# One more wait on GpSimd ahead of the last four weight chunks' low parts

## What was changed

One line is added to GpSimd's program, between the padding of the last three experts' rows and the low parts of the last four early chunks (one chunk in each of four steps): GpSimd now waits for the semaphore `t_back`, which VectorE raises when it has written `back`.

```diff
             for e in range(SP_PADS, E):
                 pad(pool, e, st_pad_pool)
+            pool.wait_ge(t_back, 1)
             for i in range(NT + 1, len(STEP_CH)):
                 low_parts(i)
```

## The program it belongs to

```python
probs = softmax(xf @ gate_w)                      # xf: 1024 x 256, eight experts
w, idx = top_k(probs, 2)
w = w / w.sum(axis=-1, keepdims=True)
comb = zeros((n, 8)).at[arange(n)[:, None], idx].add(w)
for e in range(8):
    y = silu_mul(xf @ expert_gate_up[e]) @ expert_down[e]
    out = out + comb[:, e:e + 1] * y
return out + silu_mul(x @ base_gate_up) @ base_down
```

## Baseline

| | before |
|---|---|
| median of 3 executions | 256.27 us (256.19 to 256.45) |
| profiled execution | 255.76 us, of which the traced span 254.1 us |
| TensorE busy | 223.8 us (88% of the span) |
| VectorE, ScalarE, GpSimd busy | 142.8, 105.3, 133.4 us |
| TensorE busy in the 15.80 us from 102.70 to 118.50 | 9.91 us, at a granted clock of 0.78 |
| TensorE busy in the 124.00 us from 130.00 on | 119.67 us, at a granted clock of 1.00 |
| TensorE idle ahead of the transpose at 129.07 us (released by a load of `x_in`) | 2.65 us |

### One profiled run, no edit

The page is one execution under the profiler, slowest core; times in us unless marked ns, Lnnn a source line. Parts: engine busy times, 40 slices in busy tenths (PEclk is TensorE's granted clock), DMA queues, the critical chain, the costliest instruction groups (busy, mean ns, idle before and its releaser), DMA issues.

```text
span 254.1 us, 5173 instructions
## 1 busy us (share of the span) xinstructions
PE 223.8 (88%) x1380; PEld 195.8 (77%) x1381; DVE 142.8 (56%) x401; ACT 105.3 (41%) x190; POOL 133.4 (52%) x106
## 2 busy tenths in 40 slices
PE   0678999999978869199869999999999999999993
PEld 0557989888877558178768988988988898898882
DVE  1387788989878596973513333433423423333775
ACT  2376645456432634207423343343343344334320
POOL 3129764766657857804300799999980000077710
PEclk9979999999999998959999999999999999999999
DMA  5853583322354747000731144343111111144641
GB/s 185 332 166 112 154 288 131 125 81 102 128 168 138 238 144 240 30 23 21 268 110 59 42 144 144 126 154 132 41 62 62 41 58 56 51 144 145 184 128 62
DMA packets 21484, 31.89 MB, mean 125 GB/s; under 512 B 2688, under 2 KB 17408, under 8 KB 21472
## 3 DMA queue, kind: packets, MB, share of 16 engines
q1 hardware_dynamic: 18496, 22.43, 27.2%
q0 software_dynamic: 2976, 9.31, 11.0%
HBM read 22.43 MB, written 9.31 MB: 125 GB/s over the span
## 4 chain that ended last, share of the span: by engine, by line
PE 78%; DVE 10%; DMA 7%; issue 2%; ACT 1%; SPq 1%; DVEq 0%
PE ps_up L888 40%; PE ps_dn L888 25%; PE ps_at L877 7%; DMA x_in<-rows_in 4%; PE ps_xT L877 3%; DVE reach_s L790 3%; DMA raw<-in_ctx_dram 3%; DVE gap L683 1%; DVE xres L842 1%; PE ps_x L877 1%; PE ps_rt L938 1%; PE ps_up L900 1%; ACT hid L478 1%; PE ps_at L900 1%; DVE hid L737 1%
## 5 line engine op out<-in xcount | busy, mean ns | idle before, releaser
L357 POOL TENSOR_TENSOR w_lo<-raw,w_hi 128x1024 fp32r<-128x1024 f32 x27 | 64.6, 2404 | 24.7 <-DVE xn L629 12.8
L569 DVE TENSOR_TENSOR aT_lo<-ps_at,aT_hi 128x512 fp32r<-128x512 f32 (+1 forms) x39 | 31.2, 799 | 42.5 <-ACT aT_hi L442 41.8
L888 PE MATMUL ps_up<-w_lo,xT_hi 128*128 (+1 forms) x156 | 53.2, 423 | 2.1 <-DVE w_lo L569 2.0
L888 PE MATMUL ps_up<-w_hi,xT_hi 128*128 (+1 forms) x156 | 49.9, 402 | 0.0
L888 PE MATMUL ps_up<-w_hi,xT_lo 128*128 (+1 forms) x156 | 49.9, 402 | 0.0
L737 DVE TENSOR_TENSOR hid<-hid,ps_up 128x512 f32<-128x512 f32 x31 | 21.3, 687 | 40.3 <-PE ps_up L888 39.0
L442 ACT ACTIVATE aT_hi<-ps_at 128x512 fp32r<-128x512 f32 (+1 forms) x39 | 26.8, 687 | 30.6 <-PE ps_at L877 30.6
L888 PE MATMUL ps_dn<-w_lo,aT_hi 128*128 128x256 f32 (+1 forms) x188 | 32.4, 302 | 6.1 <-DVE xres L742 5.4
L888 PEld LDWEIGHTS ps_up<-w_hi,xT_hi 128*128 128x128 f32 x156 | 30.3, 194 | 6.9
L888 PEld LDWEIGHTS ps_up<-w_hi,xT_lo 128*128 128x128 f32 x156 | 30.1, 193 | 6.8 <-DVE xT_lo L569 0.2
L431 POOL DMA_INDIRECT raw<-rows_done,back x16 | 15.5, 968 | 37.1 <-DMA rows_done<-y_out 32.5
(11 more groups left out here) (118 smaller groups left out, 240.5 us busy)
## 6 DMA issues: line engine op xcount, KB each, us to landing
raw<-_ffn_expert_gate_up_dram SPq DMA_DIRECT2D x10, 512.0 KB, 3.7
x_in<-rows_in SPq DMA_DIRECT2D x31, 128.0 KB, 2.0
raw<-_ffn_expert_gate_up_dram POOLq DMA_DIRECT2D x6, 512.0 KB, 3.8
rows_done<-y_out SPq DMA_DIRECT2D x23, 128.0 KB, 1.7
raw<-n_L_ffn_expert_down_dram SPq DMA_DIRECT2D x5, 512.0 KB, 3.6
raw<-n_L_ffn_expert_down_dram POOLq DMA_DIRECT2D x3, 512.0 KB, 3.9
raw<-in_ctx_dram SPq DMA_DIRECT2D x1, 1024.0 KB, 6.6
raw<-_L_ffn_base_gate_up_dram SPq DMA_DIRECT2D x2, 512.0 KB, 8.1
```

Of the source, the lines that this page charges most:

```text
L357: g.tensor_tensor(w_lo[:, w:w + CH], raw[:, (h % RAW) * CH:(h % RAW + 1) * CH], w_hi[:, w:w + CH], ALU.subtract).then_inc(w_los, 1)
L569: v.tensor_tensor(out, src, hi, ALU.subtract).then_inc(done, 1)
L888: last = m(dst, lhs(k)[a], rhs(k)[b], start=(n == 0 and k == 0), stop=(n == len(parts) - 1 and k == ks - 1))
```

## Timing with the edit

Change in run time: -3.2%.

The changed kernel took 247.9 us in the median of four executions (246.11 to 249.59 us), the kernel before 256.23 us beside it (255.03 to 256.45 us). The ratio is 0.9684, with a 95% interval of 0.9624 to 0.9744: faster by about 3%. Measured a second time, the same changed kernel took 247.65 us (247.06 to 247.83 us), beside 255.79 us for the kernel before. Ratios leave out executions that ran over 1.5% above the fastest of their kernel, so a ratio can differ a little from the quotient of two medians. The profiled execution took 246.89 us, with a span of 245.3 us instead of 254.1 us.

What follows compares the result with a forecast made beforehand. The prediction took TensorE to be bound by VectorE where the change acts. 5.39 us of waiting and 3.40 us of clock (8.8 us), with some 0.2 us of overlap, made about 9.0 us: 247.4 us, 246.3 to 249.4 us in 8 of 10 cases.

Steps and rivals of the forecast that it cites:

- 5.4 us of waiting: TensorE's idle time until the sum of the second shared tile freed its product buffer: all 5.39 us would go.
- 3.4 us of clock: TensorE's work from 108.13 to 114.87 us, slowed after the wait: 6.74 us would become 3.34 us, 3.40 us back.
- 0.2 us of overlap: Back-to-back products of TensorE overlap once the wait is gone: some 0.2 us more gained.
- The held instruction: VectorE's table instruction ahead of the second shared tile's sum, held while GpSimd works: 7.51 us should become about 0.3 us.
- What was added: GpSimd's low parts start near 105.5 us instead of 99.93 us, and four of them end near 115 us.
- The first routed row block: This row block, no longer hidden, may cost up to 0.4 us.
- The wait for a row block behind the weight loads: A later wait of 2.65 us that should only move along.
- The way to a slower time: If GpSimd does not hold VectorE, low parts and weight loads slip about 5 us: about 259 us; chance of slower 0.04.

## Review

### Why the prediction was right, and where it was wrong

**The main cause of the outcome** is a hold of VectorE by GpSimd. While GpSimd made three low parts of weights, both inputs in SBUF, a small instruction of VectorE's table program, also with both inputs in SBUF, stood still until they were done: 7.51 us for one that takes 0.33 us by itself. Behind it in VectorE's program stood the sum that TensorE needed to go on, and TensorE waited 5.39 us for it. The change puts GpSimd's low parts behind the tables, so the hold falls away: the instruction took 0.33 us, and the wait of 5.39 us is gone. Two runs show that this is the cause and that the order is only a means to it: with the operands of the caught instructions moved to PSUM, the memory that TensorE's products go to, and GpSimd's low parts at their old place in its program, the kernel took 248.13 us instead of 255.32 us; with the new wait added to that, the ratio to the kernel before moved only from 0.9674 to 0.9661, so the new wait had nothing left to gain that these runs can show (the intervals reach about 1% to either side).

**The time** was forecast as 247.4 us, 246.3 to 249.4 us; measured were 247.9 us and, a second time, 247.65 us. Beside the kernel before that is a gain of 8.3 and 8.1 us, where 9.0 us had been added up.

**The gain on TensorE's path** was forecast as 5.4 us of waiting, 3.4 us of clock and 0.2 us of overlap, 9.0 us together. Between matched instructions of TensorE in the two traces, 5.62 us were gained across the wait (with the overlap) and 3.39 us behind it, 9.01 us together. The sum held.

**The share put down to the clock was mis-sized.** The prediction said that 3.4 us were lost because TensorE's clock fell after the idle time (the granted clock was 0.53 from 108 to 115 us, that is, nearly all of it at the lower level of 1.2 GHz). The trace of the kernel before shows about 2.3 us of clock: from the second group of products behind the wait on, TensorE took 5.05 us, where the changed kernel took 2.79 us. The other 1.1 us were a second effect of the hold: that second group started 1.69 us after the first instead of 0.56 us, since VectorE had the rest of the tables to do before it wrote the low part that these products need. With 25 products that nobody uses put into TensorE's idle time, the clock stayed at 1.00 there, but the kernel took 254.37 us beside 255.79 us, a gain that is not clear of noise, and TensorE waited 1.69 us for VectorE. As the change takes away both effects, the sum did not suffer.

**The held instruction was drawn too narrowly.** The prediction read the hold as one between two engines that work on operands in SBUF, and took one instruction, the one with 184 elements, as the one that is held. That instruction was caught in one trace only. With six results moved to PSUM, a scale-and-add with a single SBUF input was caught, for 6.95 us; with the unused products in TensorE's idle time, it was a difference of two rows of 23 numbers, for 7.51 us. In each of these traces the instruction of the kind (two inputs in SBUF, or this scale-and-add) that came as GpSimd began was caught, so mending a part of them gained nothing (ratio 0.997, interval 0.9914 to 1.0026). Not every instruction that reads SBUF is held: in the kernel before, MAX8 at 88.72 us took 0.17 us and FIND_INDEX8 at 89.11 us 0.16 us, both while GpSimd made a low part. The Trainium skill, page "SBUF — State Buffer", section "Who interferes with whom", says that a VectorE instruction with two SBUF inputs contends with a GpSimd instruction that reads SBUF, and that one with at most one SBUF input, outside VectorE's modes with two ports, does not; it counts `tensor_scalar` among those that can enter such a mode. The traces agree: under the low parts, the product for the way back took 2.42 us from SBUF alone and 0.29 us with one input in PSUM, and the scale-and-add 6.95 us and 0.17 us. In which mode the scale-and-add ran, no run here shows.

**What was added cost little, as forecast, with one exception.** The low parts began at 104.18 us (forecast: near 105.5 us) and ended at 113.63 us (near 115 us). The first routed row block cost TensorE 0.3 us (up to 0.4 us). The wait for a row block behind the weight loads moved along and stayed at 2.62 us (2.65 us before). Not foreseen was that the clock fell behind this wait: 5.08 us for work that took 3.35 us a tile earlier. The kernel before showed a clock of 1.00 there, but one of 0.57 near 94 us, where the changed kernel was at 1.00; in these two traces 1.58 us gained and 1.69 us lost in this way nearly cancel. That is luck, as the forecast had a term for neither.

**The way to a slower time** (the table stays where it is, since GpSimd is not what holds VectorE) did not come: the instruction fell from 7.51 to 0.33 us.

**How far GpSimd has to wait** was not asked in the prediction. With a wait that ends one table earlier the kernel took 249.47 us, beside 247.65 us with the full wait: three instructions of the way back were held for 2.06 to 2.42 us each and TensorE waited 4.00 us, but its waits for row blocks fell from 3.5 to 0.8 us.

### What to carry to other kernels

Where a small VectorE instruction in a trace is many times longer than its like and ends when a GpSimd instruction on SBUF ends, suspect that GpSimd holds it, as it did here, and look at what stands behind it in VectorE's program. Either keep GpSimd's SBUF work out of the stretch in which VectorE's chain is on the critical path, or give each VectorE instruction there one PSUM input; here both gave the same 3%. Mending a part of the chain was of no use here, as the next instruction of the kind was caught.

### What the runs showed that had not been expected

- A held instruction may have to wait for more than one GpSimd instruction. Three low parts of about 2.4 us each, back to back, held one VectorE instruction for 7.51 us in two traces and for 6.95 us in another; with the wait that ends one table earlier, each of three VectorE instructions was held by a single low part (2.31, 2.42 and 2.06 us). What decides this was not tried.
- By their recorded starts the held instruction can come first: 101.40 us, where GpSimd's first low part is recorded from 101.77 us on (with the unused products in TensorE's idle time). The order of recorded starts does not tell who is held.
- Behind waits of much the same length TensorE's clock fell in some traces and not in others: 2.62 us (changed kernel, 0.57 from 124.5 to 128.5 us), but 2.65 us in the kernel before with 1.00 from 129 to 133 us.
- The same hold stands at one more place, and the change leaves it there. The difference of the two best router values takes 0.14 to 0.15 us in each of the first seven row tiles. In the eighth it lasted until GpSimd had made two other low parts (92.23 us before, 92.33 us after); the first row is of the kernel before, the second of the changed kernel:

```profile
89.19 3.06 DVE L683 TENSOR_TENSOR gap<-top 128x1 f32<-128x1 f32 x1
```

```profile
91.06 1.30 DVE L684 TENSOR_TENSOR gap<-top 128x1 f32<-128x1 f32 x1
```

Behind it TensorE waited 2.19 us in the kernel before and 1.43 us in the changed kernel for a result that stands after it in VectorE's program. What it would bring to free this instruction, too, was not measured.
